# First node stage of a graph network: gathered sums scaled in one operation, added by TensorE, and a bias contraction over 128 rows

**Trace summary.** The page is one execution under the profiler, slowest core; times in us unless marked ns, Lnnn a source line. Parts: engine busy times, 40 slices in busy tenths (PEclk is TensorE's granted clock), DMA queues, the critical chain, the costliest instruction groups (busy, mean ns, idle before and its releaser), DMA issues. The chain is left out here.

```text
span 4271.3 us, 76046 instructions
## 1 busy us (share of the span) xinstructions
PE 3299.5 (77%) x13926; PEld 2118.5 (50%) x13997; DVE 2831.6 (66%) x10068; ACT 1814.8 (42%) x5563; POOL 2088.3 (49%) x2203
## 2 busy tenths in 40 slices
PE   0779999888988999966665566566566566799999
PEld 0665555455554555555554344344444444444466
DVE  6987888677776888878885333333333588766677
ACT  0006666533235666656665222222222233344478
POOL 0007777544346777633333777777777555300000
PEclk9999999977678999999998666666666799999999
DMA  1003333356553333378885222222222587644499
GB/s 27 0 3 99 107 106 106 111 173 179 169 174 90 105 104 103 99 244 261 264 261 183 73 82 79 80 81 79 81 81 78 147 230 230 189 152 152 146 357 362
DMA packets 428348, 603.25 MB, mean 141 GB/s; under 512 B 64285, under 2 KB 221728, under 8 KB 428284
## 3 DMA queue, kind: packets, MB, share of 16 engines
q1 hardware_dynamic: 348860, 417.63, 29.7%
q0 software_dynamic: 79424, 185.00, 16.8%
HBM read 366.86 MB, written 235.52 MB: 141 GB/s over the span
## 5 line engine op out<-in xcount | busy, mean ns | idle before, releaser
L823 PE MATMUL conv_mul_ps<-bases,conv_xT 128*128 128x512 f32 x1600 | 826.4, 599 | 1.5 <-ACT conv_xT L807 1.5
L1025 POOL DMA_INDIRECT node_ag<-sums,pair_i x392 | 371.4, 947 | 585.3 <-DVE node_z L1297 256.1
L766 DVE SCALAR_TENSOR_TENSOR conv_part<-conv_mul_ps,conv_edge,conv_part 128x128 f32<-128x128 f32 x1600 | 481.6, 345 | 194.8 <-ACT conv_part L801 193.3
L744 POOL DMA_INDIRECT conv_xg<-in_x,src_i x400 | 386.8, 967 | 430.6 <-PEq L119 308.9
L854 PEld LDWEIGHTS conv_sum_ps<-conv_val,conv_same 128*128 128x128 f32 x1600 | 284.6, 188 | 447.9 <-ACT conv_val L867 329.6
L922 POOL DMA_INDIRECT att_qg<-q,dst_i x400 | 378.9, 947 | 155.6 <-issue 121.7
L744 POOL DMA_INDIRECT conv_xg<-h,src_i x400 | 382.4, 956 | 138.7 <-issue 115.0
L922 POOL DMA_INDIRECT att_xg<-x,src_i x400 | 380.2, 950 | 122.0 <-issue 122.0
L936 DVE COPY att_edge<-edge 128x4 f32 (+1 forms) x100 | 22.0, 221 | 614.5 <-PE att_sum_ps L854 598.2
L801 ACT ACTIVATE conv_part<-conv_mul_ps,conv_edge 128x128 f32<-128x128 f32 x800 | 294.2, 368 | 241.0 <-PE conv_mul_ps L823 240.6
L998 PE MATMUL att_kv_ps<-qkv,att_xT 128*128 128x256 f32 x800 | 371.3, 563 | 0.7 <-ACT att_xT L981 0.7
(11 more groups left out here) (246 smaller groups left out, 7074.3 us busy)
## 6 DMA issues: line engine op xcount, KB each, us to landing
sums<-conv_out SPq DMA_DIRECT2D x100, 272.0 KB, 2.4
att<-att_out SPq DMA_DIRECT2D x100, 272.0 KB, 2.5
sums<-conv_out SPq DMA_DIRECT2D x100, 256.0 KB, 2.4
node_ht<-in_x SPq DMA_DIRECT2D x97, 256.0 KB
h<-node_hs SPq DMA_DIRECT2D x97, 256.0 KB, 2.5
node_ht<-h SPq DMA_DIRECT2D x97, 256.0 KB
node_xt<-in_x SPq DMA_DIRECT2D x97, 256.0 KB, 2.8
x<-node_x SPq DMA_DIRECT2D x97, 256.0 KB, 3.3
```

What stands on the lines that cost most here:

```text
L744: pool.indirect_dma_start(out=xg[s.h][:, u, :], out_offset=None, in_=nodes, in_offset=bass.IndirectOffsetOnAxis(ap=c.src_i[:, t:t + 1], ax ...
L766: nc.vector.scalar_tensor_tensor(into, mul_ps[u][:, b, :], edge4[s.h][:, u, at_coe + b:at_coe + b + 1], part[:, u, b - 1, :], ALU.mult, AL ...
L823: nc.tensor.matmul(mul_ps[u][:, :, :].rearrange("p b d -> p (b d)"), slot(xT, s)[:, u, :], basis, start=True, stop=True).then_inc(mul, 1)
L1025: pool.indirect_dma_start(out=pair, out_offset=None, in_=table, in_offset=bass.IndirectOffsetOnAxis(ap=idx, axis=0)).then_inc(gathered[s.h ...
```

**Starting point.**

| What | Value |
|---|---|
| Time, median of 3 runs (lowest, highest) | 4274.46 us (4268.09, 4276.26) |
| The profiled execution's own time | 4273.06 us |
| Its span | 4271.3 us |
| Mean granted TensorE clock in it | 0.879 |
| Busy: TensorE, VectorE, ScalarE, GpSimd | 77%, 66%, 42%, 49% |
| Relu of the first node stage, first and last start | 861.0 us, 1295.1 us (98 groups) |
| Gathers of this stage | 196 by GpSimd, 947 ns median to issue one, 3.6 us median to landing (over all rows of that line) |
| DMA share in 900 to 1250 us | 0.60, 177 GB/s |

**Reference program.**

```
h = node_feat @ W_emb + b_emb
norm = _edge_norm(etype, dst, h.dtype)
for l in range(L):
    W = jnp.einsum('rb,bdf->rdf', w_coe[l], bases[l])
    T = jnp.einsum('nd,rdf->rnf', h, W)
    msg = T[etype, src] * norm
    agg = jax.ops.segment_sum(msg, dst, num_segments=N)
    h = agg + h @ self_loop[l]
    h = bn_gamma[l] * (h - bn_mean[l]) * jax.lax.rsqrt(bn_var[l] + BN_EPS) + bn_beta[l]
    h = jax.nn.relu(h)
```

**Patch.** The product of gathered sums and norm becomes one VectorE operation on 128x512 that writes a new tile zs. TensorE adds zs into the PSUM tile by a matmul with the identity, which opens the accumulation. The relu reads PSUM directly. The tile c.bias is widened from 33 to 128 rows, its other rows are zero, and the bias matmul contracts over all 128 rows of the turned tile (whose columns past 33 are zero already). The waits are moved to fit, and the VectorE part that came two steps later is gone.

```diff
--- before.py
+++ after.py
@@ -265,6 +265,7 @@
             nc.vector.memset(c.eps[:, 0:1], BN_EPS)
             nc.vector.memset(c.eps[:, 1:2], EPS)
             nc.vector.memset(c.ones16[:, :], 1.0)
+            nc.vector.memset(c.bias[:, :, :], 0.0)
             nc.vector.memset(c.shift16[:, :, :], 0.0)
             nc.vector.memset(c.before[:, :, :], -1)
             nc.vector.memset(c.after[:, :, :], PAD_DST)
@@ -1065,10 +1066,10 @@
     ph = Phase(nc, "node0")
     KINDS = JN * TYPES + 1
     skip2 = ph.sb("skip2", [P, 2], I32)
-    ag, ht, hs, z = (ph.sb2("ag", [P, JN, CNT], n=U), ph.sb2("ht", [P, JN, D], n=U), ph.sb2("hs", [P, JN, D], n=U),
-                     ph.sb2("z", [P, JN, D], n=U))
+    ag, ht, hs = ph.sb2("ag", [P, JN, CNT], n=U), ph.sb2("ht", [P, JN, D], n=U), ph.sb2("hs", [P, JN, D], n=U)
     hT = ph.sb2("hT", [P, GROUP])
     key, top, norm = ph.sb("key", [P, JN, TYPES]), ph.sb("top", [P, JN]), ph.sb2("norm", [P, JN], n=U)
+    zs = ph.sb2("zs", [P, JN, D], n=U)
     top_i, low_i = ph.sb("top_i", [P, JN], I32), ph.sb("low_i", [P, JN], I32)
     typed, typedT = ph.sb2("typed", [P, P], n=U), ph.sb2("typedT", [P, P])
     typedT_ps, typed_set = ph.ps2("typedT_ps", [P, P]), ph.sem("typed_set")
@@ -1103,11 +1104,14 @@
 
             def body(at):
                 if s := at(3):
+                    pe.wait_ge(rectified, after(s, 4))
+                    pe.wait_ge(scaled, after(s))
+                    nc.tensor.matmul(mul_ps[s.h][0:s.p, :, :], c.ident[0:s.p, 0:s.p], zs[s.h][0:s.p, :, :],
+                                     start=True, stop=False)
+                    pe.wait_ge(typed_copied, after(s))
+                    nc.tensor.matmul(mul_ps[s.h][0:s.p, :, :], slot(typedT, s)[:, 0:s.p], c.bias[:, :, :],
+                                     start=False, stop=False)
                     pe.wait_ge(copied, after(s))
-                    pe.wait_ge(typed_copied, after(s))
-                    pe.wait_ge(scaled, after(s, 4))
-                    nc.tensor.matmul(mul_ps[s.h][0:s.p, :, :], slot(typedT, s)[0:KINDS, 0:s.p], c.bias[:, :, :],
-                                     start=True, stop=False)
                     multiply_rows(nc, c, 0, mul_ps[s.h], slot(hT, s), s).then_inc(mul, 1)
                 if s := at(2):
                     pe.wait_ge(typed_copied, after(s, 2))
@@ -1127,8 +1131,8 @@
             def body(at):
                 if s := at(5):
                     act.wait_ge(stored[s.h], vacated(s))
-                    act.wait_ge(scaled, after(s))
-                    nc.scalar.activation(hs[s.h][0:s.p, :, :], z[s.h][0:s.p, :, :], ACT.Relu).then_inc(rectified, 1)
+                    act.wait_ge(mul, after(s))
+                    nc.scalar.activation(hs[s.h][0:s.p, :, :], mul_ps[s.h][0:s.p, :, :], ACT.Relu).then_inc(rectified, 1)
                 if s := at(2):
                     act.wait_ge(mul, after(s, 2))
                     act.wait_ge(typed_turned, after(s))
@@ -1147,14 +1151,6 @@
                 nc.vector.memset(typed[h][:, KINDS:], 0.0)
 
             def body(at):
-                if s := at(4):
-                    p = s.p
-                    dve.wait_ge(mul, after(s))
-                    dve.wait_ge(rectified, after(s, U))
-                    for j in range(JN):
-                        last = nc.vector.scalar_tensor_tensor(z[s.h][0:p, j, :], ag[s.h][0:p, j, 0:D], norm[s.h][0:p, j:j + 1],
-                                                              mul_ps[s.h][0:p, j, :], ALU.mult, ALU.add)
-                    last.then_inc(scaled, 1)
                 if s := at(2):
                     p, links = s.p, []
 
@@ -1162,7 +1158,6 @@
 
                         links.append(op.then_inc(norm_step, 1))
                         dve.wait_ge(norm_step, s.k * LINKS + len(links))
-                    dve.wait_ge(scaled, after(s, U))
                     shift_pairs(nc, c, dve, s, ag, skip2, CNT, gathered, shifted)
                     counts, keys = ag[s.h][0:p, :, D:], mid(c.keys[0:p, :], JN)
                     some = c.some[0:p, bass.ds(s.k * 2, 2), :].rearrange("p a b -> p (a b)")
@@ -1178,7 +1173,10 @@
                     dve.wait_ge(typed_turned, after(s, U))
                     nc.vector.tensor_tensor(typed[s.h][0:p, 0:KINDS - 1].rearrange("p (j t) -> p j t", t=TYPES), counts,
                                             bc(norm[s.h][0:p, :], TYPES), ALU.mult).then_inc(typed_set, 1)
-            timeline(dve, FULL, True, 5, body)
+                    dve.wait_ge(mul, after(s, U))
+                    nc.vector.tensor_tensor(zs[s.h][0:p, :, :], ag[s.h][0:p, :, 0:D], bc(norm[s.h][0:p, :], D), ALU.mult)\
+                        .then_inc(scaled, 1)
+            timeline(dve, FULL, True, 3, body)
     ph.close()
 
 
@@ -1668,7 +1666,7 @@
         c.ones16, c.shift16 = keep("ones16", [P, P], BF16), keep("shift16", [P, JN, D], BF16)
         c.w_emb, c.b_emb = keep("w_emb", [P, D]), keep("b_emb", [P, 1])
         c.coe32, c.block, c.bias = (keep("coe32", [JN * TYPES, BASES]), keep("block", [JN * TYPES, JN]),
-                                    keep("bias", [JN * TYPES + 1, JN, D]))
+                                    keep("bias", [P, JN, D]))
         c.bases, c.loop = keep("bases", [P, LAYERS, BASES, D]), keep("loop", [P, LAYERS, D])
         c.coe, c.bn = keep("coe", [P, LAYERS, TYPES * BASES]), keep("bn", [P, LAYERS, 4, D])
         c.qkv, c.wo, c.w1, c.w2 = keep("qkv", [P, 3 * D]), keep("wo", [P, D]), keep("w1", [P, 2 * D]), keep("w2", [P, 2, D])
```

**After the run.** Run time went down by 2.4%.

| | Before | After |
|---|---|---|
| Time, median (lowest, highest) | 4271.27 us (4266.16, 4276.26), 4 runs | 4170.66 us (4169.91, 4171.17), 4 runs |
| Ratio to before | 1 | 0.9764 (95% interval 0.9747 to 0.9781) |
| Relu of the first node stage, first and last start | 861.0, 1295.1 us | 858.8, 1191.8 us |
| One group on average (97 intervals) | 4.475 us | 3.433 us |
| Granted TensorE clock, 900 us to 1250 us (before), 1150 us (after) | 0.73 | 1.00 |

The 98 groups take 333.0 us from first to last relu where they took 434.1 us. These 101.1 us are nearly all of the 103.1 us between the two spans, so all other stages together account for about 2 us. In the page after, the digits of the clock are 9 (90% or more) without a break for the first 21 of 40 slices, up to the attention stage.

What follows compares the result with a forecast made beforehand. VectorE and TensorE were taken to limit the first node stage in turns, VectorE alone after the change. The loop going from 4.475 to about 4.0 us, 0.47 times 98, saves 46 us: 4228 us, range 4208 to 4264.

Steps and rivals of the forecast that it cites:

- The clock would rise to 1.00: First node stage: TensorE's granted clock, 0.73 before, was expected to be full, as the second node stage holds 1.00 at 66% busy.
- 128 rows and a busier engine: First node stage: with both, the clock drops, blamed on a bias matmul feeding 33 of 128 rows, should vanish.
- this stage alone: First node stage: claimed to be the only one whose TensorE clock falls, to 0.73 at 88% busy.
- What the clock is worth: VectorE's loop before, first node stage: 4.12 us plus a 0.26 us gap, about 4.4 us, against 4.475 us a group.
- The new loop of 3.95 us: VectorE, first node stage: loses four node_z (1.12 us), gains one product (0.68 us), no longer waits for the previous group's matmuls.
- TensorE needs 3.9 us at full clock, hidden behind VectorE: First node stage: 2.85 us a group at full clock plus 1.03 us for the identity matmul, hidden if the clock is full.
- The added bias rows cost TensorE nothing: Bias matmul, first node stage: it keeps its columns, so the added rows should cost nothing.
- Gathers and transfers have room: First node stage: they have room, since the gather of a group is released two steps earlier; no size given.
- The way to a slower kernel (4357 us): First node stage: clock stays 0.73, TensorE needs 5.3 us a group, time about 4357 us; chance of slower 0.10.

**Why the prediction was wrong in size and right in kind.**

The forecast was 4228 us (4208 to 4264) from a loop that would shrink from 4.475 to 4.0 us a group. Measured were 4170.66 us and 3.433 us a group. The main cause of the gain is VectorE's loop: in the middle of the stage it takes 3.52 us a group instead of 4.07 us, and TensorE at half clock no longer holds it up, as it did for 24.4 of 250 us before. The step of the prediction that failed is the length of that loop, read as 4.4 us at full clock where the runs show 4.07 us. The change has two halves, and each was run alone:

| | Bias over 33 rows | Bias over 128 rows |
|---|---|---|
| Four node_z operations on PSUM | 4.475 us a group, clock 0.73 | 3.990 us, clock 1.00 (kernel: 4221.32 us) |
| One product and identity matmul | 3.494 us, clock 1.00 (kernel: 4178.36 us) | 3.433 us, clock 1.00 (kernel: 4170.66 us) |

The microseconds a group are those between relus, averaged over the stage. With the widened contraction alone the group lost 0.485 us (times 97: 47 us), and the fused product brought another 0.557 us (54 us) on top of it. The order matters: the fused half alone is worth 89 us, and the clock is 1.00 with it too; the wide contraction is then worth only about 8 us (4178.36 against 4170.66 us).

**The clock would rise to 1.00: right.** It was forecast from the second node stage, which holds 1.00 at 66% busy. With the contraction widened and nothing else, this stage held 1.00 at 69% busy, and with 64 rows the clock was 0.84. So in the kernel before it was the rows fed to this one matmul that moved the clock, and rows of zeros did it too. But "128 rows and a busier engine" were named as if both were needed: each half of the change was enough alone. With 33 rows, the identity matmul added and TensorE busy without a break the clock was 1.00, so the changed kernel's own clock says nothing of the rows; the widening alone does. The forecast also spoke of this stage alone as one that falls; between 2330 and 3330 us of the kernel before the clock was 0.68 as well, with TensorE 59% busy. The comparison with the second node stage holds all the same.

The Trainium skill, TensorE: Matmul & The Clock Gate, section "Part 1: The HAM clock gate", says that the gate follows how busy the engine has been recently. The fused half with 33 rows agrees with it (100% busy, 1.00); the widened half doesn't by itself, since its busy share fell from 88% to 69% while the clock rose from 0.73 to 1.00, and here the measurement decides. Part of the 88% is the half clock itself, which makes matmuls longer; but from 940 to 950 us of the kernel before, with the clock at 1.00, TensorE was 69% busy as well, and there the clock did not stay.

**What the clock is worth: the step that failed first.** The sum took VectorE's loop at full clock as "about 4.4 us", from 4.12 us of work plus a gap of 0.26 us, both read off one group. So restoring the clock seemed worth 4.475 less 4.4, under 0.1 us a group. At full clock the loop is 3.97 us in three groups of four: the gap comes once in four groups, and in the others the next node_z starts about 0.15 us before the end of node_typed is recorded, so their durations don't add up. With the contraction widened and nothing else changed, the average was 4.07 us in the middle of the stage and 3.990 us between relus over all of it, so the clock was worth 0.485 us a group, not under 0.1. The 4.475 us were a mixture: groups of about 4 us while the clock was full, and groups of 5 us and more while it was not, such as the one from node_z at 1051.47 us to node_z at 1056.64 us.

**The new loop of 3.95 us: too long, by the same step.** It was that 4.4 us less the 0.44 us between 1.12 and 0.68 us. The 0.44 us was sound: in the changed kernel with four products of 0.87 us in place of one of 0.68 us the interval grew by 0.19 us, exactly that difference. In the middle of the stage the interval fell from 4.07 to 3.52 us, which is 0.44 us of operations and about 0.10 us for the lengthened fourth interval (4.38 against 3.97 us, over four groups), which is gone. Why that gap existed, and why it went, the profile doesn't say (it calls it "issue").

**TensorE needs 3.9 us at full clock, hidden behind VectorE: right that it is hidden, wrong in size.** The sum was 2.85 us as before plus 1.03 us for the identity matmul. The first term was sound: with the contraction widened alone, and so at full clock, TensorE was busy 172.13 us in 250, 2.80 us a group. After the whole change it is 246.78 us for about 71 groups, 3.48 us each, so the added matmul cost 0.67 us of busy time. Records of neighbouring matmuls overlap (0.33, 0.60, 1.10, 1.02 and 1.05 us in one group of the kernel after, 4.10 us together), so their durations can't be added either. If the 3.9 us had been true, TensorE would have set the pace. As it is, it has next to no room: it is 99% busy, though leaving the whole bias matmul out left the time at 4168.68 us and the relus at 3.444 us a group, so it is not the limit.

**The added bias rows cost TensorE nothing: right, and they even saved a little.** In the fused kernel TensorE took 3.55 us a group with 33 rows and 3.48 us with 128. The last section shows where.

**Gathers and transfers have room: right.** The transfers went from 177 to 228 GB/s and no wait of VectorE for a gather is recorded between 900 and 1150 us.

**The way to a slower kernel (4357 us), a clock that stays at 0.73: it did not happen.** Every run with 128 rows, and the one with 33 rows and a TensorE that was always busy, held 1.00 in the middle of this stage.

**What to carry to other kernels.**

A stage with two engines near their limits and a falling TensorE clock should be costed at full clock first: find stretches where the clock is 1.00 in the trace of before and read several intervals of the loop there, at least as many as the loop is unrolled by (4 here), instead of adding durations of one. The kernel before had such a stretch, 940 to 950 us at a clock of 1.00, and the interval of 3.98 us from 945.28 to 949.26 us could be read in it; the four groups from 945.28 to 961.69 us took 4.10 us each. This is its window, then the starts of node_z in and behind it:

```profile
940.00:950.00 10.00, 6.93 (x39) 4.35 (x38) 8.10 (x38) 2.93 (x7) 4.73 (x5) 1.00 0.70 205
```

```profile
945.28 1.12 DVE L1155 SCALAR_TENSOR_TENSOR node_z<-node_ag,node_norm,node_mul_ps 128x128 f32<-128x128 f32 x4 [0.26 <-issue]
949.26 1.12 DVE L1155 SCALAR_TENSOR_TENSOR node_z<-node_ag,node_norm,node_mul_ps 128x128 f32<-128x128 f32 x4
953.22 1.12 DVE L1155 SCALAR_TENSOR_TENSOR node_z<-node_ag,node_norm,node_mul_ps 128x128 f32<-128x128 f32 x4
957.30 1.12 DVE L1155 SCALAR_TENSOR_TENSOR node_z<-node_ag,node_norm,node_mul_ps 128x128 f32<-128x128 f32 x4
961.69 1.12 DVE L1155 SCALAR_TENSOR_TENSOR node_z<-node_ag,node_norm,node_mul_ps 128x128 f32<-128x128 f32 x4 [0.26 <-issue]
```

If a matmul feeds few rows and the clock falls, widening its contraction with zero rows is a change of a few lines that brought 46 us here; if TensorE is busy all the time anyway, it brings little (about 8 us here).

**What the runs showed of the hardware that was not expected.**

The granted clock followed the rows of one matmul in otherwise equal kernels: 0.73, 0.84 and 1.00 for 33, 64 and 128 rows, with the added rows zero. The values between are averages over two levels: with 64 rows the clock was 0.50 from 910 to 920 us and 1.00 from 930 to 940 us. Both levels are seen within one timeline of that kernel; at half clock the matmuls of the self loop take 2.07 us and node_z waits for them, at full clock they take 1.16 us and it doesn't:

```profile
1000.97 2.07 PE L1058 MATMUL node_mul_ps<-loop,node_hT 128*128 128x128 f32 x8
1003.08 1.12 DVE L1156 SCALAR_TENSOR_TENSOR node_z<-node_ag,node_norm,node_mul_ps 128x128 f32<-128x128 f32 x4 [0.94 <-PE node_mul_ps L1058]
...
1009.25 1.16 PE L1058 MATMUL node_mul_ps<-loop,node_hT 128*128 128x128 f32 x8
...
1011.46 1.12 DVE L1156 SCALAR_TENSOR_TENSOR node_z<-node_ag,node_norm,node_mul_ps 128x128 f32<-128x128 f32 x4
```

A partly filled contraction was also seen to hold up weight loads. In the fused kernel with 33 rows the weight loads before the bias matmul sat idle once for 0.76 us a group, and those of the self loop once more; with 128 rows it was twice 0.24 us each, at the same clock and with equal columns. These are the rows of weight loads of the kernel after and then of the fused kernel with 33 rows, both for 900 to 1150 us (busy us, mean ns, idle before):

```profile
L1058 PEld LDWEIGHTS node_mul_ps<-loop,node_hT 128*128 128x128 f32 x569 | 74.8, 192 | 34.2 <-issue 34.2
L1112 PEld LDWEIGHTS node_mul_ps<-bias,node_typedT 128*128 128x128 f32 x142 | 27.0, 190 | 34.0 <-issue 34.0
```

```profile
L1058 PEld LDWEIGHTS node_mul_ps<-loop,node_hT 128*128 128x128 f32 x568 | 68.7, 191 | 53.8 <-issue 53.8
L1112 PEld LDWEIGHTS node_mul_ps<-bias,node_typedT 33*128 33x128 f32 x140 | 20.6, 184 | 53.1 <-issue 53.1
```

The idle time went from 34 to 53 or 54 us on both, and from the start of the bias matmul to the start of the loop matmuls passed 1.06 us (1001.66 to 1002.72) instead of 0.86 us (1033.41 to 1034.27). With 64 rows the hold-up was the 0.76 us of 33 rows, not less, as this row of the otherwise unchanged kernel with 64 rows shows:

```profile
1009.25 0.97 PEld L1058 LDWEIGHTS node_mul_ps<-loop,node_hT 128*128 128x128 f32 x8 [0.76 <-issue]
```

Its clock was 0.84 against 0.73 all the same, so the hold-up does not explain the difference between these two.

The Trainium skill, TensorE: Matmul & The Clock Gate, section "Step-by-step: what each phase is for", says that a weight load is pulled ahead of running matmuls when the row groups don't conflict or when it goes to the background buffer. The shorter idle time with 128 rows shows earlier loads, but which of these conditions a matmul of 33 or 64 rows fails, no run here shows.
